# New position tables for the two halves of a fused four-layer kernel, with P*V of the second half one position later

**Profiler page.** One profiled execution on the slowest core, in us unless ns is written; L12 is line 12 of the kernel. 1 busy time (PEld: TensorE's weight loads), 2 busy tenths in 40 slices (PEclk: granted clock), 3 DMA queues, 4 the chain that ended last, 5 costly groups with the idle time before them and its releaser, 6 DMA issues. The chain is left out here.

```text
span 1272.1 us, 37377 instructions
## 1 busy us (share of the span) xinstructions
PE 1147.4 (90%) x13196; PEld 807.7 (63%) x13196; DVE 971.9 (76%) x2399; ACT 826.3 (65%) x1794; POOL 602.0 (47%) x1131
## 2 busy tenths in 40 slices
PE   1599999999999999999999899898889898889985
PEld 1256666666666666666666666666666676666664
DVE  3568877878878778778876767888888888888743
ACT  1157776777777767767766566676666676666662
POOL 4323323323323333233233557777777777777652
PEclk9999999999999999999999999999999999999986
DMA  7644443343343443433434243444444444444400
GB/s 215 149 99 110 99 97 96 84 109 88 87 113 79 97 104 88 97 98 82 108 78 96 63 110 86 109 102 119 116 106 102 107 104 118 118 108 101 95 11 22
DMA packets 107356, 126.21 MB, mean 99 GB/s; under 512 B 15361, under 2 KB 95906, under 8 KB 97826
## 3 DMA queue, kind: packets, MB, share of 16 engines
q1 hardware_dynamic: 104352, 118.31, 38.3%
q10 hardware_dynamic: 2818, 5.51, 1.5%
HBM read 84.46 MB, written 37.75 MB: 96 GB/s over the span
## 5 line engine op out<-in xcount | busy, mean ns | idle before, releaser
L491 ACT ACTIVATE probs<-b 128x512 f32<-128x512 f32 x896 | 527.5, 597 | 352.5 <-PE b L926 341.5
L671 DVE TENSOR_REDUCE negmax<-a 128x2 f32<-128x512 f32 (+1 forms) x896 | 603.0, 682 | 170.8 <-PE a L905 160.7
L905 PE MATMUL a<-kstack,qstack 72*128 72x256 bf16 (+1 forms) x2048 | 353.1, 264 | 14.9 <-DMA kstack<-parts_scratch 10.9
L926 PE MATMUL b<-qstack,kstack 75*128 75x256 bf16 (+1 forms) x2048 | 348.5, 262 | 0.9 <-ACT probs L491 0.9
L949 PE MATMUL o<-probs,vpad 128*32 128x256 f32 (+1 forms) x4096 | 249.6, 362 | 34.5 <-POOL probs L374 33.0
L374 POOL TENSOR_SCALAR_AFFINE_SELECT probs<-probs 128x256 f32<-128x256 f32 (+1 forms) x384 | 197.9, 523 | 91.6 <-ACT probs L491 88.5
L905 PEld LDWEIGHTS a<-kstack,qstack 72*128 72x128 bf16 x2048 | 188.8, 99 | 68.5 <-DVE negmax L671 16.4
L926 PEld LDWEIGHTS b<-qstack,kstack 75*128 75x128 bf16 x2048 | 169.0, 98 | 91.3 <-issue 39.6
L949 PEld LDWEIGHTS o<-probs,vpad 128*32 128x32 f32 x4096 | 108.1, 109 | 136.3 <-POOL probs L374 52.6
L902 PE MATMUL a<-mask,ident_bf 128*128 128x256 bf16 (+1 forms) x384 | 119.5, 311 | 1.2 <-DVE negmax L671 1.2
L385 POOL TENSOR_TENSOR resid<-qk,parts 128x512 f32<-128x512 f32 x64 | 74.0, 1156 | 91.4 <-ACT parts L538 91.4
(11 more groups left out here) (134 smaller groups left out, 1710.4 us busy)
## 6 DMA issues: line engine op xcount, KB each, us to landing
qstack<-parts_scratch SPq DMA_DIRECT2D x192, 192.0 KB
kstack<-parts_scratch SPq DMA_DIRECT2D x192, 192.0 KB
parts_scratch<-parts SPq DMA_DIRECT2D x64, 384.0 KB, 2.6
parts_scratch<-parts SPq DMA_DIRECT2D x64, 128.0 KB, 2.5
out_dram<-x_sb SPq DMA_DIRECT2D x32, 128.0 KB, 6.7
qstack<-maxT SPq DMA_DIRECT2D x64, 24.0 KB
w_late<-in_w_late_dram ACTq DMA_DIRECT2D x1, 1345.0 KB, 20.0
f_down<-in_wa_down_dram SPq DMA_DIRECT2D x32, 32.0 KB
```

The source lines that it names most:

```text
L491: nc.scalar.activation(probs[:, layer.probs_at(it.n, c), :], bank_b[c % 2][:, :], ACT.Exp)\
L671: nc.vector.tensor_reduce(out=negmax[:, it.n % 2, qt, heads[0]:heads[-1] + 1], in_=bank_a[c % 2][:, :].rearrange("p (h k) -> p h k", k=key ...
L905: mm = nc.tensor.matmul(ps[:, i * keys:(i + 1) * keys], qstack[0:KROWS, it.n, h * T + qt * P:h * T + qt * P + P], kstack[0:KROWS, it.n, h ...
L926: mm = nc.tensor.matmul(bank_b[c % 2][:, i * nq:(i + 1) * nq], kstack[0:KROWS + MROWS, it.n, h * T + kt * P:h * T + kt * P + P], qstack[0: ...
```

**Old kernel.**

| | before |
|---|---|
| median of 3 runs | 1269.61 us (1267.52 to 1275.28) |
| profiled execution, its own time | 1273.78 us |
| span of the profile | 1272.1 us |
| TensorE matmul busy | 1147.4 us, 90% |
| VectorE busy | 971.9 us, 76% |
| ScalarE busy | 826.3 us, 65% |
| GpSimd busy | 602.0 us, 47% |
| granted TensorE clock | 0.99 |
| TensorE busy, 340 to 640 us (first half) | 293.34 of 300 us |
| TensorE busy, 700 to 1000 us (second half) | 269.78 of 300 us |
| GpSimd busy in the same two stretches | 89.44 us, 209.82 us |

**Task.**

```python
x = x + attention_0(_layernorm(x))   # 16 heads of 8, with biases, no mask
x = x + experts(_layernorm(x))       # one of 8 adapters per sequence, by reconstruction loss
x = x + attention_1(_layernorm(x))   # 16 heads of 8, rope, causal
x = x + mix(_layernorm(x))           # receptance-gated, squared relu

# attention_1
qkv = x @ W_attn                      # q, k, v by head
q = _apply_rope(q, cos, sin); k = _apply_rope(k, cos, sin)
att = jnp.einsum('bhqd,bhkd->bhqk', q, k) * (1.0 / np.sqrt(D))
att = jax.nn.softmax(jnp.where(causal, att, -jnp.inf), axis=-1)
y = jnp.einsum('bhqk,bhkd->bhqd', att, v).transpose(0, 2, 1, 3).reshape(B, T, C) @ W_proj

# experts: losses of 8 small autoencoders, then
a = jax.nn.relu(jnp.einsum('btd,bdr->btr', x, Wa_down[idx]) + ba_down[idx][:, None, :])
out = x @ W_base + b_base + jnp.einsum('btr,bro->bto', a, Wa_up[idx]) + ba_up[idx][:, None, :]

# mix
xr = mu_r * x + (1.0 - mu_r) * x_prev;  xk = mu_k * x + (1.0 - mu_k) * x_prev
out = sigmoid(xr @ W_r) * (jnp.square(relu(xk @ W_k)) @ W_v)
```

**Modification.** Both tables get new positions. In the second half P*V runs three positions behind the last chunk of its block instead of two, and the last block's at position 2 of the next step instead of 1. GpSimd's second remainder (rest2) moves from position 11 to position 0 of the next step, its difference (M_DELTA) from position 11 to position 1 of the next step, each behind the mask of that position. The down projection of an expert, the square and the value projection of the mix also go to the next step. In the first half the chunk of scores a is issued ahead of the chunk of scores b, as it already was in the second half; the gram matmuls (F_GRAM) go from position 0 to 2, the back transpose (TBACK) from 9 to 10. No instruction is added or taken away.

```diff
--- before.py
+++ after.py
@@ -66,6 +66,14 @@
 
     def kind(self):
         return 1 if self.g >= NB else 0
+
+    def remainder(self):
+
+        return self.item(4) if self.kind() == 0 else self.item(3) if self.g > NB else None
+
+    def down(self):
+
+        return self.ffn(-4) if self.kind() == 0 else self.ffn(-5) if self.g > NB else None
 
     def ffn(self, k):
 
@@ -141,21 +149,21 @@
 
 
 AT = (
-    dict(F_GRAM=0, TX=1, LAST_PV=2, F_TX=3, QK=4, TMAX=5, F_LOSS=5, TOUT=7, F_UP=8, TBACK=9,
+    dict(F_GRAM=2, TX=1, LAST_PV=2, F_TX=3, QK=4, TMAX=5, F_LOSS=5, TOUT=7, F_UP=8, TBACK=10,
          F_H=11, Y=12, V=13, F_DOWN=15, PV_AFTER=3, M_KR=None, M_TX=None, M_V=None,
-         STATS=1, F_MOMENTS=2, CENTRE=4, COSINES=6, ROPE_SUM=7, F_EXPERT=6, DIVIDE=8, F_UPDATE=9,
+         STATS=2, F_MOMENTS=3, CENTRE=4, COSINES=6, ROPE_SUM=7, F_EXPERT=6, DIVIDE=8, F_UPDATE=9,
          F_STATS=10, F_BIAS=12, UPDATE=13, F_CENTRE=14,
          M_MIXED=None, M_GATE=None, M_CENTRE=None, M_STATS=None,
          F_HID=0, MOVE_X=2, OUT=3, F_MOVE_X=4, MOVE_Q=5, MOVE_K=6, SWAP=5, MOVE_MAX=6, ROUND1=7, ROUND2=9, MOVE_BACK=10,
          F_RELU=13, MOVE_V=14, M_ACT=None, M_SQUARE=None, M_MOVE_X=None,
-         SPLIT=0, RSTD=2, BIAS=5, SINES=6, REST1=8, REST2=10, F_RSTD=12, M_RSTD=None, M_DELTA=None),
-    dict(TX=0, F_DOWN=11, F_GRAM=1, F_TX=1, LAST_PV=1, QK=2, F_LOSS=3, TMAX=5, TOUT=5, V=6, F_UP=7, TBACK=8,
-         M_KR=8, F_H=9, M_TX=9, Y=10, M_V=11, PV_AFTER=2,
-         M_MIXED=0, F_STATS=0, M_GATE=1, F_MOMENTS=2, M_CENTRE=2, COSINES=4, F_EXPERT=4, ROPE_SUM=5,
-         F_CENTRE=6, DIVIDE=6, STATS=7, M_STATS=8, F_UPDATE=8, F_BIAS=10, CENTRE=10, UPDATE=11,
-         MOVE_X=1, F_HID=0, OUT=2, F_MOVE_X=2, MOVE_MAX=6, SWAP=3, MOVE_Q=3, MOVE_K=4, ROUND1=7, MOVE_V=7, MOVE_BACK=9,
-         M_ACT=9, ROUND2=10, M_SQUARE=10, M_MOVE_X=10, F_RELU=11,
-         SPLIT=0, F_RSTD=1, SINES=4, RSTD=8, REST1=9, M_RSTD=10, REST2=11, M_DELTA=11, BIAS=11),
+         SPLIT=0, RSTD=3, BIAS=5, SINES=6, REST1=8, REST2=10, F_RSTD=12, M_RSTD=None, M_DELTA=None),
+    dict(TX=0, F_DOWN=1, F_GRAM=1, F_TX=2, M_V=1, LAST_PV=2, QK=3, F_LOSS=3, V=4, TOUT=6, TMAX=6, F_UP=7, M_TX=8,
+         TBACK=9, M_KR=9, F_H=10, Y=11, PV_AFTER=3,
+         STATS=0, F_STATS=1, M_CENTRE=1, M_STATS=2, F_MOMENTS=2, M_GATE=3, M_MIXED=4, F_EXPERT=4, COSINES=5,
+         F_CENTRE=6, DIVIDE=7, ROPE_SUM=8, F_UPDATE=8, CENTRE=9, F_BIAS=11, UPDATE=11,
+         M_SQUARE=0, MOVE_X=1, F_HID=2, OUT=3, F_MOVE_X=3, SWAP=4, MOVE_Q=4, MOVE_K=4, MOVE_V=5, MOVE_MAX=7,
+         M_MOVE_X=9, ROUND1=9, MOVE_BACK=10, M_ACT=10, ROUND2=11, F_RELU=11,
+         REST2=0, M_DELTA=1, F_RSTD=2, SPLIT=3, SINES=5, RSTD=6, M_RSTD=8, REST1=10, BIAS=11),
 )
 
 
@@ -468,10 +476,10 @@
                     if p == at["M_RSTD"] and S.mix(-2):
                         inverse_spread(S.mix(-2), m_meanvar_done, m_vareps_done, m_rstd_done,
                                        m_meanvar, m_vareps, m_rstd)
-                    if p == at["REST2"] and S.item(PROJECT):
-                        rest2(S.item(PROJECT))
-                    if p == at["M_DELTA"] and S.mix(-3):
-                        difference(S.mix(-3))
+                    if p == at["REST2"] and S.remainder():
+                        rest2(S.remainder())
+                    if p == at["M_DELTA"] and S.mix(-4):
+                        difference(S.mix(-4))
                     if p == at["BIAS"] and S.item(NORM) and not S.item(NORM).layer.causal:
                         add_bias(S.item(NORM))
             steps(step)
@@ -646,8 +654,8 @@
                         move_back(S.item(DONE))
                     if p == at["M_ACT"] and S.mix(-4):
                         m_activate(S.mix(-4))
-                    if p == at["M_SQUARE"] and S.mix(-4):
-                        m_square(S.mix(-4))
+                    if p == at["M_SQUARE"] and S.mix(-5):
+                        m_square(S.mix(-5))
                     if p == at["M_MOVE_X"] and S.mix(-3):
                         m_move_x(S.mix(-3))
                     if p == at["ROUND2"] and head:
@@ -1127,7 +1135,10 @@
             def f_project_down(f, S):
                 pe.wait_ge(f_adapter_loaded, f.count(64))
 
-                pe.wait_ge(S.item(DONE).layer.sig.x_updated, S.item(DONE).count())
+                if S.kind() == 0:
+                    pe.wait_ge(S.item(DONE).layer.sig.x_updated, S.item(DONE).count())
+                else:
+                    m1_free_of_update(S)
                 nc.tensor.matmul(m1[0:R, 0:T], f_down[:, :], f_xnT[:, f.n, :], start=True, stop=True)\
                     .then_inc(f_down_in_psum, 1)
 
@@ -1186,11 +1197,9 @@
                 for p in range(positions(S)):
                     if p == at["TX"] and head:
                         transpose_x(head, S)
-                    if S.kind() == 0 and it:
-                        score_b(it, p)
                     if scored and p < scored.layer.NA:
                         score_a(scored, p)
-                    if S.kind() == 1 and it:
+                    if it:
                         score_b(it, p)
                     if p == at["F_GRAM"] and S.ffn(-4):
                         f_gram(S.ffn(-4))
@@ -1226,10 +1235,10 @@
                         project_out(done)
                     if S.kind() == 0 and p == at["V"] and S.item(CARRY):
                         project_v(S.item(CARRY), S)
-                    if p == at["M_V"] and S.mix(-4):
-                        m_project_v(S.mix(-4))
-                    if p == at["F_DOWN"] and S.ffn(-4):
-                        f_project_down(S.ffn(-4), S)
+                    if p == at["M_V"] and S.mix(-5):
+                        m_project_v(S.mix(-5))
+                    if p == at["F_DOWN"] and S.down():
+                        f_project_down(S.down(), S)
             steps(step)
```

**Forecast.** TensorE, 90% busy in a fixed order, was taken to set the pace. 1269.6 - 24 (mask) - 8 (back transpose) + 2 (late mixing) gives 1240; plus 3 for new waits, 1243 us, between 1222 and 1264.

**Outcome.** Change in run time: -3.7%.

| | before | after |
|---|---|---|
| median | 1268.57 us (1266.86 to 1275.28, 4 runs) | 1221.99 us (1218.5 to 1226.34, 4 runs) |
| ratio | | 0.9625, 95% interval 0.9576 to 0.9674 |
| span of the profile | 1272.1 us | 1221.9 us |

A forecast was written before the change was run, and what follows sets the result against it.

The forecast's parts named there:

- The step that failed most: the halving of the back transpose's wait: First half: back transpose waits 0.5 us a step, 16 us over 32 steps; half, 8 us, taken as gain.
- Order of a and b chunks there moves work and removes none.: First half: issuing score chunks a ahead of b was given no gain of its own.
- The two thirds of the mask's wait: Second half: P*V's wait for GpSimd's mask, 1.14 us a step, 36 us over 32 steps; two thirds, 24 us, taken.
- 0.39 us wait for the cosines: Second half: the maxima's transpose waits 0.39 us every step; both move one position, so the wait was left in place.
- 3 us for new waits: Whole kernel: 3 us added for waits that new positions open, taking 1240 to 1243 us.
- The late mixing at the end: End of the kernel: the later mixing adds about 2 us.
- The way to the other side: Second half: parts stored 2 us later, stacks land late, about 1.5 us a step; 1290 us. Slower by over 1%: 0.08.
- a wait on TensorE is time to be had: Both halves: TensorE, 90% busy with a fixed order, sets the pace; where it waits, time can be taken out.

**Why the prediction was too cautious, and where its reasons failed.**

**What was right.** TensorE's largest wait in the second half, that of P*V for GpSimd's mask (1.14 us a step), goes entirely: 26.4 us in 400 us before, none after. (It was the P*V of the item's last block that stood there, not that of the third, as the prediction has it.) The first half's back transpose does wait for VectorE's division, and the wait goes. The direction was right; the time, 1221.99 us, came out 21 us below the predicted 1243 and just below the range.

**The main cause.** By the starts of the steps in the two profiles, 50.2 us apart, the gain has two parts of like size: 22.6 us in the first half and its filling, 25.8 us in 21 steady steps of the second.

In the first half the cause is shown: moving the back transpose one position and nothing else took the kernel before to a ratio of 0.9863, about 17 us, and its wait for the division, 13.4 us in 500 us, left the list.

In the second half, P*V no longer waits for a mask that stood behind the remainder and the difference in GpSimd's list. Inside the new table this is needed: with both moves taken back out of the kernel after, the wait returned and the ratio was 0.9964, a step 17.90 us; with only P*V put back the ratio was 0.9566, with only GpSimd's order put back 0.9626, a step 16.01 and 16.13 us. Either move alone does it, and the two together gain no more than one. The 17.90 us overstate the wait's price: 0.37 us of them are spells at half clock, and GpSimd there waits 1.41 us for a rounding that the new table has later. But removing this wait is not enough: in the old table it gave 0.14 us of the 1.23 us a step. The rest of the new table is needed as well, and which of its moves is open.

**The step that failed most: the halving of the back transpose's wait.** The prediction took 0.5 us a step, 16 us, and booked 8 for the whole first half; the kernel after was 22.6 us ahead there. The single move measured 0.51 us a step and 17 us in all. TensorE was busy for 293 of 300 us there, so almost nothing else could take the freed time: the discount had no row behind it. The rest of the 22.6 us was booked at nothing: the order of the chunks, next, and the filling of the pipeline, some 3 us of it chance.

**"Order of a and b chunks there moves work and removes none."** True, and beside the point: the a chunk first, alone, gave 0.22 us a step and 0.4%. VectorE's maxima start one b chunk earlier against TensorE's list, so the division behind them ends earlier and the same wait shrinks (0.53 us from the chunk before to the back transpose, where it was 0.74; read from the trace). Together the step lost 0.66 us, not 0.73, for the wait was only 0.52 us. The last 0.1 us or so is in the traces alone: the gram matmuls (32 columns wide) took 1.27 us up to the full-width transpose behind them, and 1.16 us up to P*V, also 32 wide, that follows them now. The Trainium skill's page "TensorEngine Tiling (Array Packing)", section "Key Properties", says that a change of tiling mode drains TensorE; these two starts agree with it in direction, and no run isolates it.

**The two thirds of the mask's wait.** The prediction booked 24 of 36 us, left the 0.39 us wait for the cosines in place, and added 3 us for new waits: 21 us. Measured over the steady steps: mask and cosines, 1.56 us a step together, gone, 0.31 us of new wait for the square of the mix, net 1.23 us by the step, which over 32 steps would be 39 us. It did not come in full: the ten steps between the halves took 196.8 us against 196.6. TensorE's waits there do not explain this: the up projection's wait for the division grew from 1.4 to 7.9 us, but all that are listed sum to 9.5 us where they were 13.9. What does, as far as the traces go, is its clock: in the kernel after it was granted 0.50 for 6.8 and 3.4 us there, behind 20 us in which it was busy for 18.46, and in the kernel before not at all. With P*V put back, whose trace has no such spell there, the same ten steps took 192.6 us, and the two steps with the spells account for 4.0 us of the 4.2. So two errors met: too little for the steady steps, and nothing for the clock between them. What brings the spells, no run shows.

**The late mixing at the end** was to cost 2 us; the tail was 2.0 us shorter. That the new table did this is not shown: with the back transpose alone moved, and the second half untouched, the tail was as short (96.7 us against 98.8). **The way to the other side**, the stacks landing late, did not happen: waits of scores for the stacks of parts sum to 0.6 us in 400.

**Why the reasoning was thinner than its success.** It said that a wait on TensorE is time to be had. In the old table that is false. With P*V one position later alone, the mask's wait all but vanished and the step went only from 17.33 to 17.19 us, the kernel to a ratio of 1.0068 (some 3 us of it a spell at half clock): TensorE waited for VectorE's maxima instead. With the mixing moved as well it waited for the cosines, 17.17 us; with the transposed maxima moved too, the waits in its records were down to 0.6 us a step, and the step was 17.19 us. With P*V later and GpSimd's old order in the new table it was 16.13 us. So something other than these three waits held the pace, and the rest of the new table, GpSimd's order apart, freed it. Which move did is open. The trace of the last of the old-table kernels points at VectorE's statistics at position 7, for which GpSimd waits 1.38 us before a string of work without a gap over 0.2 us that ends in the very mask that P*V waits for; the new table has them at position 0. This was read, not run, and the old table with GpSimd's new order alone was not run either. GpSimd's own list is worked off in order in every timeline here, the mask at 911.41 us of the kernel before after the remainder at 909.74 and the difference at 910.85; the Trainium skill's page "PSUM — Partial Sum Buffer", section "Engine vs sequencer instructions", says the same of ScalarE, VectorE and GpSimd queues, and the trace agrees.

**What to carry to other kernels.**

A wait that repeats in every step of a pipelined list was worth its whole length where the waiting engine was otherwise full (98% here: 0.52 us of wait gave 0.51 us a step). Where it has other idle time (90% here), take the one wait away in thought and ask which engine's string of work ends next: equal step lengths with different waits (17.17 to 17.19 us in three kernels) suggest that a ring through several engines sets the pace. Look in such a ring for the engine that waits first and then runs without a gap, and try to move what it waits for, not only what waits for it; here that was not tried by itself.

Before a few microseconds between two profiles are put down to an edit, look at the granted clock of the same stretch. Here 4 us of one difference and 8 us of another were spells at half clock, and the medians of more executions did not show the second at all.

**What the hardware showed that I had not expected.**

A single position of one transpose was worth 1.4% of a kernel of 1270 us. Between profiles of kernels whose first half is the same, one filling step (the fifth) took 15.6 to 19.4 us, and the steady steps behind it agreed within 0.01 us; spans of single profiles can thus differ by 3 to 4 us where medians do not.

On one core at a mean granted clock of 0.98 to 0.99, the missing part is not spread out. Apart from the start and the end of the kernel, it comes in spells of 3.4 or 6.8 us at a granted 0.50, and one of 3.4 us made a step of the kernel with both moves taken back about 1.6 us longer. The four executions of the kernel after lie in the order of their clock, from 1218.5 us at 0.991 to 1226.34 us at 0.982.
